# Edge work first, row normalization beside the first projection, one half of y kept on chip, and chunk one-hots as four single-scalar comparisons

**Trace summary.** One profiled execution on the slowest core, in us unless ns is written; L12 is line 12 of the kernel. 1 busy time (PEld: TensorE's weight loads), 2 busy tenths in 40 slices (PEclk: granted clock), 3 DMA queues, 4 the chain that ended last, 5 costly groups with the idle time before them and its releaser, 6 DMA issues.

```text
span 1606.6 us, 22632 instructions
## 1 busy us (share of the span) xinstructions
PE 1390.0 (87%) x7624; PEld 1170.1 (73%) x7624; DVE 950.3 (59%) x1881; ACT 437.1 (27%) x871; POOL 620.7 (39%) x560
## 2 busy tenths in 40 slices
PE   1469989859998869999969999666999999999996
PEld 1358778848778857777757777535897897897894
DVE  7966555645645368898866555595426436436431
ACT  2112011211111215565542000302324324324220
POOL 3588888888888702222211111003022122122210
PEclk9579999979999979999989999656999999999998
DMA  4320221230212230000036334407366566566531
GB/s 136 79 68 4 54 55 19 35 84 3 55 31 41 36 103 21 20 21 21 21 89 179 124 102 136 146 2 216 107 180 199 144 185 200 143 194 195 146 103 34
DMA packets 70381, 149.79 MB, mean 93 GB/s; under 512 B 19734, under 2 KB 30142, under 8 KB 70305
## 3 DMA queue, kind: packets, MB, share of 16 engines
q1 hardware_dynamic: 45400, 108.64, 21.9%
q0 software_dynamic: 22896, 38.65, 11.2%
q10 hardware_dynamic: 2009, 1.51, 0.3%
HBM read 116.19 MB, written 34.82 MB: 94 GB/s over the span
## 4 chain that ended last, share of the span: by engine, by line
PE 74%; DVE 15%; DMA 4%; issue 4%; ACT 1%; ACTq 0%; SPq 0%; POOL 0%; DVEq 0%; POOLq 0%; PEldq 0%
PE P L1252 20%; PE P L1253 20%; PE P L1254 20%; PE P L1404 6%; PE P L1511 2%; DVE s_lo L817 1%; PE P L1457 1%; DMA bq<-bqkv 1%; PE P L1317 1%; DVE hits L1154 1%; DMA yraw<-y_d 1%; DMA attn_d<-sa 1%; PE P L1277 1%; PE P L1396 1%; PE P L1331 1%
## 5 line engine op out<-in xcount | busy, mean ns | idle before, releaser
L696 POOL DMA_INDIRECT rec_d<-rec_b,place_e x320 | 405.8, 1268 | 133.3 <-issue 133.3
L1252 PE MATMUL P<-s_hi,xt_hi 128*125 128x512 f32 x480 | 205.1, 427 | 3.9 <-DVE s_lo L817 3.9
L1253 PE MATMUL P<-s_lo,xt_hi 128*125 128x512 f32 x480 | 192.6, 401 | 0.0
L1254 PE MATMUL P<-s_hi,xt_lo 128*125 128x512 f32 x480 | 192.2, 401 | 0.0
L1252 PE MATMUL P<-ex_hi,s_hi 128*128 128x392 f32 x512 | 176.5, 345 | 5.2 <-PE P L1254 5.2
L1253 PE MATMUL P<-ex_lo,s_hi 128*128 128x392 f32 x512 | 175.0, 342 | 0.0
L1254 PE MATMUL P<-ex_hi,s_lo 128*128 128x392 f32 x512 | 174.4, 341 | 0.0
L753 POOL DMA_INDIRECT out<-arow,places_tok x32 | 41.4, 1293 | 332.4 <-DVE arow L1226 323.5
L705 POOL TENSOR_TENSOR mvt<-ohd,rl_b 128x252 f32<-128x252 bf16 x104 | 64.1, 616 | 198.2 <-DVE ohd L981 198.2
L1215 DVE TENSOR_TENSOR gf<-sg,P 128x392 f32<-128x392 f32 x32 | 18.0, 563 | 200.6 <-ACT sg L631 200.6
L1076 DVE TENSOR_TENSOR s_lo<-raw,s_hi 128x512 fp32r<-128x512 f32 x192 | 121.4, 687 | 0.0
(11 more groups left out here) (258 smaller groups left out, 2733.2 us busy)
## 6 DMA issues: line engine op xcount, KB each, us to landing
raw<-wmain SPq DMA_DIRECT2D x32, 512.0 KB, 5.4
raw<-wpre SPq DMA_DIRECT2D x32, 512.0 KB, 5.5
raw<-wgate SPq DMA_DIRECT2D x32, 512.0 KB, 4.4
raw<-wpost SPq DMA_DIRECT2D x32, 512.0 KB, 4.8
rec_d<-rec_b,place_e POOLq DMA_INDIRECT x320, 2.6
attn_d<-sa SPq DMA_DIRECT2D x8, 625.0 KB
xin<-x SPq DMA_DIRECT2D x10, 448.0 KB
y_d<-ty SPq DMA_DIRECT2D x20, 224.0 KB
```

The lines of the kernel that those rows point to most:

```text
L696: pool.indirect_dma_start(out=rec_d, out_offset=bass.IndirectOffsetOnAxis(ap=place_e[:, k:k + 1], axis=0), in_=rec_b[:, k, :].bitcast(F32) ...
L1252: mm(out, lh, rh, start=first, stop=False)
L1253: mm(out, lh, rl_, start=False, stop=False)
L1254: return mm(out, ll, rh, start=False, stop=last)
```

**Starting point.**

| | before |
|---|---|
| time, median of 3 | 1611.13 us |
| profiled execution | 1608.28 us, span 1606.6 us |
| TensorE busy / VectorE / ScalarE / GpSimd | 1390.0 / 950.3 / 437.1 / 620.7 us |
| mean granted TensorE clock | 0.919 |

**Task.**

```python
xn = _layernorm(x)
# graph convolution
c = edge_w * rsqrt(w_out[src] * w_in[dst])          # w_out, w_in: edge_w summed by src, by dst
xs = xn * rsqrt(deg_out)[:, None]
agg = segment_sum(xs[src] * c[:, None], dst) * rsqrt(deg_in)[:, None]
gnn = relu(agg @ W + b)                              # the kernel computes xn @ W first, that is y
# linear attention, 16 heads of 64
pq, pk = elu(q) + 1, elu(k) + 1                      # q, k, v = xn @ W_qkv + b_qkv
kv = einsum('bshd,bshm->bhmd', pk, v)
z = 1 / (einsum('bshd,bhd->bsh', pq, pk.sum(1)) + 1e-6)
attn = einsum('bshd,bhmd,bsh->bshm', pq, kv, z)
x = x + gnn + attn
x = x + moe(_layernorm(x))                           # top 2 of 8 experts, capacity 391
```

**Modification.**

- Edge work and the first row tiles come first on VectorE. All ten tiles of x are loaded at once. Statistics are taken in batches (`STATS`), ScalarE scales the rows, and the transposes of tile i+1 and the low parts of it run inside the first projection, one tile ahead.
- Places of a block are dealt over all 64 units (block k at unit 2k-1) instead of four before the projections and the rest behind.
- xt gets one column of zeros per tile, and Q passes take 4, 4 and 2 row tiles. Attention matmuls are dealt between the steps of later passes (`DEALT`), and those of the last pair into the next half's first tiles (`TAIL`). The two biases are loaded ahead.
- The adjacency buffer is zeroed by VectorE in the last Q passes and by GpSimd after the scatter.
- The chunk groups start at step 96, that is at the thirteenth of the 20 tiles of y, and 104 groups are spread over 56 steps.
- Only the first half of y goes through HBM; the second half is split from PSUM in place. The source scale `nsc` moves from y to the adjacency blocks, whose high parts ScalarE now makes in ten operations per row tile.
- A chunk group's one-hot, one broadcast comparison of 128x500, becomes four of 128x125 of a bf16 iota with a value per partition.

```diff
-HEADB = 4
+STATS = [(0, 2), (2, 3), (3, 5), (5, 7), (7, 9), (9, 10)]
-GT0 = 2
+START = 96
+DEALT = [(1, 0), (1, 2), (1, 4), (1, 6), (2, 0)]
+TAIL = [(0, 4), (0, 6), (1, 0), (1, 2), (1, 4)]
...
-        SPOTS = 8 * (2 * NT - GT0)
+        SPOTS = 8 * (2 * NT - 1) - START
...
+            row_stats(0)
+            row_scales(0)
             dve.wait_ge(edges_in, 64)
...
-            for i in range(1, NT):
-                norm_tile(steps, i % 2, i, 32 * (i // 2 + 1))
...
-                if i >= 3 and i % 2:
-                    places((i - 3) // 2)
-            norm_lo(1, NT - 1)
+            places(0)
...
+            row_scales(1)
+            norm_lo(0)
             split_lo(0, s0_hi, s0_lo)
...
             def places_at(u):
-                if u % 2 == 0 and HEADB + u // 2 < NBLK:
-                    places(HEADB + u // 2)
+                if u % 2 and (u + 1) // 2 < NBLK:
+                    places((u + 1) // 2)
...
                 for i in range(NT):
+                    if cg == 0 and i + 1 < NT:
+                        b = i // 2 + 2
+                        if i % 2 and b < len(STATS):
+                            row_scales(b)
+                        norm_lo(i + 1)
+                        if i % 2 == 0 and b < len(STATS):
+                            row_stats(b)
+                    places_at(cg * UNITS + i)
                     dve.wait_ge(proj, cg * UNITS + (i + 1))
...
+                    if cg == HG - 1 and q in (4, 5, 7, 8):
+                        k = (4, 5, 7, 8).index(q)
+                        v.memset(adj[:, k * ZEROS // 4:(k + 1) * ZEROS // 4], 0.0)
+                split_lo(cg * 3 + 3, s0_hi, s0_lo, range(4, 8))
                 attention(cg, PAIRS - 1, st)
-                split_lo(cg * 3 + 3, s0_hi, s0_lo, range(4, 8))
-                for c in range(2):
-                    dve.wait_ge(sa_st[c], cg * 32 + 32)
-                v.memset(mv[:, :], 0.0).then_inc(bias_free, 1)
-            step = NB * BW // 4
-            for k in range(4):
-                v.memset(adj[:, k * step:(k + 1) * step], 0.0)
...
+            v.tensor_copy(iotac[:, :], iota[:, :])
             dve.wait_ge(rl_in, 16)
+            steps.then(v.tensor_copy(ends[:, :, :], rl_b[:, :, 5:7]))
 
             def one_hot(k, a, oh, done):
-                v.tensor_tensor(oh[:, k % 2, :, 0:TT], iota[:, None, :].broadcast_to([128, CG, TT]),
-                                rl_b[:, k * CG:(k + 1) * CG, a:a + 1].broadcast_to([128, CG, TT]),
-                                ALU.is_equal).then_inc(done, 1)
+                for c in range(CG):
+                    ins = v.tensor_scalar(oh[:, k % 2, c, 0:TT], iotac[:, :], ends[:, k * CG + c, a:a + 1], None, ALU.is_equal)
+                ins.then_inc(done, 1)
...
+            def y_low(i, h):
+                dve.wait_ge(yh_ok, 2 * i + (2 - h))
+                cols = slice(h * SC, (h + 1) * SC)
+                if h:
+                    v.tensor_tensor(y_lo[:, i, cols], P[0:TT, (NT + i) % 4, :], y_hi[:, i, cols].bitcast(F32), ALU.subtract).then_inc(g_evac, 1)
+                else:
+                    v.tensor_tensor(y_lo[:, i, cols], yraw[:, i % YB, :], y_hi[:, i, cols].bitcast(F32), ALU.subtract).then_inc(yl_ok, 1)
...
+            def adj_lo(i):
+                for j in range(NT):
+                    dve.wait_ge(wh_ok, i * NT + (j + 1))
+                    v.scalar_tensor_tensor(out=w_lo[:, j, :], in0=adj[:, bass.ds(i * (NT * BW) + j * BW, TT)],
+                                           scalar=nsc[:, 0, j:j + 1], in1=w_hi[:, j, :].bitcast(F32),
+                                           op0=ALU.mult, op1=ALU.subtract).then_inc(wl_ok, 1)
```

More of the change, by code:

```diff
@@ L39 @@
 KP = NCH // 4
-GT0 = 2
+START = 96
 BW = 132
 RB = 4
+ZEROS = 46 * BW
+YB = 8
 MAGIC = 1.5 * 2.0**23
-CONST = 10
+CONST = 11
 NX = 8
@@ new lines, in build @@
+        mask80 = at(WR + 24960, [80, 8, NT], F32, "mask80")
+        hs = at(WR + 25280, [80, NT], F32, "hs")
+        sel80 = at(WR + 25344, [80, NT], F32, "sel80")
+        hsel = at(WR + 25408, [80, NT, NT], F32, "hsel")
+        nch = at(WR + 25824, [TT, NB], F32, "nch")
+        incl = at(WR + 26336, [TT, NB], F32, "incl")
+        base = at(WR + 26848, [TT, NB], F32, "base")
+        iotak = at(WR + 27360, [KP, 4], F32, "iotak")
+        ge = at(WR + 27392, [KP, 4, NB], F32, "ge")
+        offk = at(WR + 28992, [KP, 4], I32, "offk")
@@ new lines, in build @@
+        low_b = at(WR + 29952, [KP, 1], F32, "low_b")
+        slot = at(WR + 29984, [KP, 2, 4], F32, "slot")
+        woffk = at(WR + 30016, [KP, 1], I32, "woffk")
+        trif = at(WR + 29024, [TT, TT], F32, "trif")
+        laterf = at(WR + 29536, [TT, BC, BC], F32, "laterf")
+        statx = at(WR + 30048, [TT, NT, 2, 6], F32, "statx")
+        mvx = at(WR + 30528, [TT, NT, 2], F32, "mvx")
+        rsx = at(WR + 30624, [TT, NT], F32, "rsx")
+        nbx = at(WR + 30688, [TT, NT], F32, "nbx")
@@ L204, in build @@
         ty = at(CST + 22816, [TT, SC], F32, "ty")
-        poff = at(A + 80000, [1, NCH], I32, "poff")
+        poff = at(CST + 20672, [1, NCH], I32, "poff")
+        ends = at(CST + 17344, [128, NCH, 2], F32, "ends")
+        iotac = at(CST + 24928, [128, TT], BF16, "iotac")
         assert NCH * 16 <= 6656 and CST + 24864 <= EBO + 4096
@@ L268, in build @@
         h2_d = dram("h2_d", [T, D])
-        x_in = [sem(f"x_in{i}") for i in range(2)]
+        x_in = [sem(f"x_in{i}") for i in range(NT)]
         edges_in = sem("edges_in")
@@ L324, in build @@
         nsc_ok = sem("nsc_ok")
-        y_in = [sem(f"y_in{i}") for i in range(4)]
+        y_in = [sem(f"y_in{i}") for i in range(2)]
         yh_ok = sem("yh_ok")
@@ L385, in in_two, with tile_of @@
                 queue.dma_start(dst[r], src[r]).then_inc(done, 16)
-        SPOTS = 8 * (2 * NT - GT0)
+        SPOTS = 8 * (2 * NT - 1) - START
         def groups_at(n, s):
-            at_ = 8 * (n - GT0) + s
-            return [k for k in range(NGR) if n >= GT0 and k * SPOTS // NGR == at_]
+            at_ = 8 * n + s - START
+            return [k for k in range(NGR) if k * SPOTS // NGR == at_]
+        def tile_of(xt, i, s):
+            return xt[:, i, s, 0:TT] if isinstance(i, int) else xt[:, i, s, 0:TT + 1]
         block = ctx.enter_context(nc.Block())
@@ L398, in _, with load_part @@
         def _(sp):
+            def load_part(g, p, first=False):
+                if not first:
+                    sp.wait_ge(lo_ok, g * 8 + 2 * p - 6)
+                sp.dma_start(raw[:, 2 * p:2 * p + 2, :], wm_v[:, g, 2 * p:2 * p + 2, :]).then_inc(raw_in[p], 16)
             def load_group(g, first=False):
                 for p in range(4):
-                    if not first:
-                        sp.wait_ge(lo_ok, g * 8 + 2 * p - 6)
-                    sp.dma_start(raw[:, 2 * p:2 * p + 2, :], wm_v[:, g, 2 * p:2 * p + 2, :]).then_inc(raw_in[p], 16)
-            for c in range(2):
-                in_two(sp, xin[:, c, :], x_v[:, c, :], x_in[c])
+                    load_part(g, p, first)
+            for i in range(3):
+                in_two(sp, xin[:, i, :], x_v[:, i, :], x_in[i])
             load_group(0, first=True)
-            for i in range(2, NT):
-                sp.wait_ge(tr_done, i - 1)
-                in_two(sp, xin[:, i % 2, :], x_v[:, i, :], x_in[i % 2])
+            for i in range(3, NT):
+                in_two(sp, xin[:, i, :], x_v[:, i, :], x_in[i])
             sp.wait_ge(gstep, 2)
@@ L422, in _ @@
                     sp.dma_start(attn_v[:, :, cg * PAIRS + j, :], sa[:, j % 2, :, :]).then_inc(sa_st[j % 2], 16)
[L423 to L428, removed]
+            sp.wait_ge(phiq_ok, 24)
+            sp.dma_start(poff[:, :], offs_d.rearrange("(o k) -> o k", o=1)).then_inc(offs_in, 16)
+            for i in range(NT):
+                sp.wait_ge(g_evac, i + 1)
+                in_two(sp, y_v[:, i, 0, :], ty[:, :], y_st[i % 2])
+                if 1 <= i <= 4:
+                    load_part(7, i - 1)
+            sp.wait_ge(lo_ok, 8 * NG)
+            for c in range(2):
+                sp.wait_ge(y_st[c], 32 * (NT // 2))
+            in_two(sp, yraw[:, :, :], y_v[:, 0:YB, 0, :], y_in[0])
+            sp.wait_ge(yl_ok, NT - YB)
+            in_two(sp, yraw[:, 0:NT - YB, :], y_v[:, YB:, 0, :], y_in[1])
             sp.wait_ge(g_evac, 2 * NT)
@@ L487, in split_hi, with norm_root, norm_rows, norm_hi @@
                     act.copy(dst[:, s, :], raw[:, s, :]).then_inc(hi_ok, 1)
[L489 to L495, removed]
-                act.wait_ge(tr_done, i + 1)
-                act.copy(xt_hi[:, :, bass.ds(i * TT, TT)].rearrange("p (b h) t -> p b h t", b=2),
-                         P[:, 2 * c:2 * c + 2, 0:500].rearrange("p b (h t) -> p b h t", h=4)).then_inc(hi_x, 1)
-            norm_root(0)
-            for i in range(1, NT):
[L502 to L507, removed]
+            def norm_root(b):
+                lo, hi = STATS[b]
+                act.wait_ge(var_ok, b + 1)
```

(155 more changed lines are left out.)

217 lines of the change are left out of this document (90 added, 127 removed).

**Estimate beforehand.** Up to the experts TensorE was taken to bound the kernel, with holes where VectorE or a transfer ends the wait. Savings of 17 + 18 + 14 + 10 + 8, near 65 us, gave 1546 us, range 1508 to 1592 us.

**Outcome.** Run time went down by 1.1%.

The changed kernel takes 1594.7 us, median of 4 runs (1591.08 to 1596.11), against 1612.26 us of the kernel before in the same measurement: a ratio of 0.9888, 95% interval 0.9866 to 0.991. The profiled executions have spans of 1606.6 and 1593.7 us. It is faster, by 18 us (1.1%) and not by 65.

What follows compares the result with a forecast made beforehand.

Steps and rivals of the forecast that it cites:

- The head: 80 to 100 us, TensorE transposing while VectorE is full: first projection starts near 60 us instead of 100, counted as 17 us.
- the passage between the halves of the heads: Between the halves TensorE idles 16 of 40 us; passages and early biases return about 18 us with the clock.
- the dealt attention: Attention matmuls dealt between steps of other work: perhaps 8 us saved.
- The earlier zeroing of the buffer: Ahead of the chunks TensorE idles 14 of 40 us; zeroing the adjacency buffer earlier returns about 14 us.
- y's first twelve tiles cover the scatter: GpSimd's scatter ends at 556.3 us regardless; twelve tiles of y cover its end, TensorE reaching the thirteenth near 590 us.
- a packed group takes about 1.9 us: Chunk stage, 104 groups in seven tiles: each takes the longer of TensorE or VectorE, about 1.9 us, no gain or loss.
- the way to the other side: Four small comparisons outlast one large: about 2.6 us per group on VectorE, 70 us more, 1616 us; chance of slower 0.06.
- The turn to the aggregation: At the turn from chunks to aggregation TensorE idles 12 of 20 us; y in place returns about 10 us.

**Why the prediction was wrong.**

The main cause: up to y TensorE saves 71 us, and nearly all of it is lost, because the chunk stage cannot begin before the scatter's end and does not get shorter when fewer tiles of y stand in it (the chunk stage is that of the 104 groups that build the adjacency matrix, and the tiles of y are dealt between them). GpSimd scatters until 555.6 us in the changed kernel and until 556.3 us in the kernel before. From there the 104 groups took 2.25 us each with 18 tiles of y between them and 2.29 us with 7, and the last sum began at 827.3 and at 827.2 us. With the groups dealt again from the third tile, so that TensorE waits out the scatter with no work, the kernel took 1580.17 us, 14 us less than the changed kernel: with 17 tiles in it the stage was only 3.3 us longer than with 7, and it started 19.2 us sooner. With the same dealing and half of the scatter left out (which leaves half of the edges out of the result) it took 1536.62 us. Between these two the stage is as long and starts 45.5 us apart, and the times are 43.6 us apart.

Point by point:

- The head, the passage between the halves of the heads and the dealt attention were counted with 43 us together (17, 18 and 8). The direction was right and the size low: the first tile of y was evacuated at 503.6 us instead of 574.7 us.
- The earlier zeroing of the buffer was counted with 14 us, the whole hole ahead of the chunks. It returned nothing: the wait of 10.8 us for VectorE's zeroing is gone, but TensorE now waits 16.3 us for low parts at the eleventh tile of y, and from 560 to 600 us it is busy for 25.5 us where it was 25.9.
- That y's first twelve tiles cover the scatter and TensorE comes to the thirteenth near 590 us: the first chunk matmul came at 586.4 us, near that, but by luck. TensorE was much earlier at y than forecast and then stood still for 16.3 us at the eleventh tile, a wait that the prediction does not have; with the low parts made early the first chunk matmul came at 572.5 us. In the kernel before it came at 592.5 us, so by then 6 of the 71 us were left. The prediction had a start at 590 us and did not compare it with the start before.
- The step that failed is the next one, that a packed group takes about 1.9 us, by whichever of TensorE and VectorE is longer, and that this "neither gains nor loses". A group took 2.29 us: 0.39 us more over 104 groups is 41 us, most of the 49 us by which the forecast of 1546 us missed. The step does not agree with itself either. The times it names for VectorE, 0.695 us for the sum and 0.68 us for each of two one-hots, add to 2.06 us, not 1.9; and 1.9 us in place of 2.26 us would be a gain of 37 us over 104 groups. The prediction counted the stage with nothing and added the lead up to y beside it; but the stage starts when it did, so the lead can only come back as a shorter stage, and even at 1.9 us about half of it would have.
- That four small comparisons cost more than one large was named as the way to the other side, at 2.6 us a group in place of 1.9, 70 us in all. The cost exists and is small: with one comparison put back in place of four, the kernel took 1589.87 us, 5 us less, with overlapping intervals.
- The turn to the aggregation was counted with 10 us and gave 8.3 us (5.9 instead of 14.2 us between the last sum and the first matmul).

Why a group does not get shorter is seen on TensorE. In the kernel before it was nearly full in the stage, in the changed kernel it is not (length, busy us of TensorE, its weight loads, VectorE, ScalarE and GpSimd with instructions, clock, DMA share, GB/s; first before, then after):

```profile
640.00:680.00 40.00, 38.81 (x292) 30.89 (x290) 33.28 (x54) 22.89 (x57) 10.97 (x18) 1.00 0.07 20
```

```profile
640.00:680.00 40.00, 34.97 (x240) 27.04 (x238) 37.54 (x161) 22.59 (x56) 10.96 (x18) 0.96 0.01 2
```

A group is four small matmuls (x4) and the large ones behind them (x8 records). TensorE's timeline of the kernel before has steps of y (L1252 to L1254) between one group and the next, without a break:

```profile
666.63 0.48 PE L1252 MATMUL P<-s_hi,xt_hi 128*125 128x512 f32 x1
666.94 0.40 PE L1253 MATMUL P<-s_lo,xt_hi 128*125 128x512 f32 x1
667.18 0.40 PE L1254 MATMUL P<-s_hi,xt_lo 128*125 128x512 f32 x1
667.42 0.25 PE L1396 MATMUL P<-rl_b,ohd 128*128 128x4 bf16 x4
667.53 1.12 PE L1404 MATMUL P<-mvt,ohs 128*125 128x128 f32 x8
```

In the changed kernel a group stands behind a group or behind a single step, and often waits for a one-hot (`ohd`) or for ScalarE's clearing of its sums (`P`):

```profile
667.34 0.55 PE L1493 MATMUL P<-rl_b,ohd 128*128 128x4 bf16 x4
667.97 1.13 PE L1501 MATMUL P<-mvt,ohs 128*125 128x128 f32 x8
669.38 0.59 PE L1493 MATMUL P<-rl_b,ohd 128*128 128x4 bf16 x4 [0.29 <-ACT P L589]
670.03 1.13 PE L1501 MATMUL P<-mvt,ohs 128*125 128x128 f32 x8
...
672.21 0.56 PE L1493 MATMUL P<-rl_b,ohd 128*128 128x4 bf16 x4 [0.35 <-DVE ohd L1067]
```

In these lines the four small matmuls take 0.55 us where they took 0.25, and behind them the large ones begin later (0.63 us after the small ones instead of 0.11). Over 200 us of the stage, from 600 us on, the large ones begin 0.49 us after the small ones in the mean instead of 0.27, and TensorE's waits ahead of a group's matmuls rise from 2.9 to 21.3 us (of the kernel before 2.3, 0.4 and 0.2; of the kernel after 11.6, 9.2 and 0.5). So the steps of y had filled time in which TensorE would have waited on the round of a group, from its matmuls over the sum and the clearing to the next matmuls in the same buffer. To take 88 of 144 steps out (a step starts the next 0.69 us later at 664.58 us of the kernel before, so 61 us of TensorE) left the round as it was. By an estimate from these numbers the waits took back some 22 us of the 61 over the whole stage and the later large matmuls as much; what took the rest is not shown; the clock may have a part in it, 0.95 in the mean of 600 to 800 us where it was 1.00.

VectorE alone does not hold that round, though it is busy for 37 of 40 us there. With 0.6 us a group less on VectorE, three source comparisons of four left out, a group still took 2.16 us, VectorE was busy for about 30 of 40 us and TensorE for about 35. That TensorE's own work does not hold it is not shown to the same degree: with two matmuls of three left out of each step between the groups a group took 2.33 us and the kernel 1601.9 us, but at a clock so much lower that TensorE's busy time hardly fell (167.4 instead of 172.2 us of 200). Which part of the round is the longest, the small matmuls, the sum or the clearing, stays open; a third buffer would tell.

The start has a smaller cause of its own. VectorE makes the low parts of the last weight group behind its wait for GpSimd's zeroing, so TensorE stops at the eleventh tile of y (16.3 us), and y's first half is reloaded only after that. With the low parts made ahead of the wait the kernel took 1582.4 us, 12 us less, with the stage 13.8 us sooner and about as long.

One page of the Trainium skill bears on the comparisons. "VectorE: DVE Perf Modes", in its section "The perf-mode tier table", gives an operation with a scalar on bf16 in SBUF four results in a cycle and an fp32 operation on two tensors one, for 2048 elements. By that rate alone the four comparisons to bf16 would take far less than the one; the trace of these 125 elements does not show it: they started every 0.165 us to bf16 and every 0.195 us to fp32, 0.66 and 0.78 us per group, against 0.60 and 0.62 us of the one in the kernel before. The same page, in its section on a fixed extra latency of each instruction, says that many small tiles pay it once for every tile, and there the trace agrees: a quarter of the elements took more than a quarter of the time. The two timelines of VectorE, first of the kernel before, then of the kernel after:

```profile
662.10 0.68 DVE L981 TENSOR_TENSOR ohd<-iota,rl_b 128x500 bf16<-128x500 f32 x1
662.69 0.70 DVE L1000 TENSOR_TENSOR adj<-adj,P 125x528 f32 x1
663.31 0.69 DVE L981 TENSOR_TENSOR ohs<-iota,rl_b 128x500 f32<-128x500 f32 x1
```

```profile
670.57 0.86 DVE L1067 TENSOR_SCALAR ohs<-iotac,ends 128x125 f32<-128x125 bf16 x4
671.35 0.74 DVE L1067 TENSOR_SCALAR ohd<-iotac,ends 128x125 bf16<-128x125 bf16 x4
672.00 0.70 DVE L1094 TENSOR_TENSOR adj<-adj,P 125x528 f32 x1
```

It is the starts that count here: from its start to the next one the sum takes 0.62 us (662.69 to 663.31 us), though its record says 0.70.

**What to carry to other kernels.**

Before counting an earlier engine as a gain, compare the time at which the next stage can start with the time at which it started; if another engine's chain holds that start, the lead is worth nothing unless the stage itself gets shorter. Work dealt into a stage of hand-overs may cost nothing there: take it out, and the hand-overs show as waits. So give such a stage the work that fits into it, and put the savings on what holds its start, here the 320 indirect DMAs of 1.6 us each: half of them left out, with the same dealing of the groups, took 43.6 us off.

**What the runs showed of the hardware that was not expected.**

- Less TensorE work made the kernel slower. With two of three matmuls left out of 56 steps TensorE waited longer ahead of the groups (26.6 instead of 21.3 us from 600 to 800 us), and the mean granted clock there was 0.87 instead of 0.95, in the lowest stretch, 720 to 760 us, 0.74 instead of 0.96, a mix of 1.2 and 2.4 GHz; the kernel took 1601.9 us instead of 1594.7.
- Four comparisons of a quarter of the length with a value per partition took longer from start to start (0.66 and 0.78 us) than one of two broadcast tensors (0.60 and 0.62 us). The records of such short instructions overlap: 0.254 us each at a start every 0.165 us, so their sum is no measure of the engine's time.
- Four matmuls of 128x4 took 0.30 us in the mean (0.24 at least) where they followed the matmul before them without a pause, and 0.55 us or more where TensorE had paused before them, in both kernels. From 600 to 800 us such a pause stood before 8 of 89 groups of the kernel before and before 49 of 85 of the changed one.
